# Token experts in 128-column blocks with paired half contractions, in an eight-core vision tower on Trainium2

## Chip, cores and metric

The kernel runs as one program on all 8 cores of one Trainium2 chip (trn2; cores 0 to 3 are one die, 4 to 7 the other). Each core has eight of the 64 images; nothing is exchanged. The metric is the device time of the slowest core, in microseconds (us).

## What is computed

An image of 224 x 224 becomes 196 tokens of 192 values (patches of 16 x 16 times a matrix). Two layers follow, each an attention-like part and a feed-forward part, all in fp32. The part that is changed here is the feed-forward of the first layer, a mixture of four experts in which each token takes one, the one with the largest logit. In the reference every expert is computed for every token, and a one-hot choice selects:

```python
logits = jnp.einsum('bsd,de->bse', x, router_w) + router_b
idx = jnp.argmax(jax.nn.softmax(logits, axis=-1), axis=-1)
dispatch = jax.nn.one_hot(idx, 4, dtype=x.dtype)
h = jnp.einsum('bsd,edh->besh', x, w1) + b1[None, :, None, :]
h = jax.nn.gelu(h, approximate=False)
y = jnp.einsum('besh,ehd->besd', h, w2) + b2[None, :, None, :]
out = jnp.einsum('besd,bse->bsd', y, dispatch) + x      # x is the layer-normed h; then h = h + out
```

Before it stands a test-time-training attention (TTT): a gradient of a small inner weight is taken per image, the weight is updated (new_w1), the queries go through it (zbar), the result is normalised per head (zb) and projected out. After it come a causal attention with 12 heads and a soft mixture of 64 experts; both are untouched.

## The kernel before, in words

All five engines have their programs written out by hand, with semaphores between them; every engine takes its instructions in the order in which they stand. The token loop (`token_stages`) runs a pipeline over the images: in step s, image f = s is embedded, normalised and projected (early part), image m = s - 1 goes through the gradient, zbar and the output projection (late part), and image n = s - 2 through the token experts. Each engine has a `body(f, m, n)` with its own order. Steps 2 to 7 carry experts for images 0 to 5; images 6 and 7 are done after the loop in an order written out between pieces of the next attention.

An image's 196 tokens stand as two tiles (t) of 98 on the partitions, or transposed, as 96 rows of the 192 dimensions in two chunks (c) by 196 tokens. Biases are a 97th row of ones in the transposed operand. On TensorE (PE), before:

- `m_turn_x` (L505, its four transposes at L91) turns the normalised tokens; ScalarE (ACT) copies them out of PSUM as m_xnT (L691). `router` (L516) makes 98 x 4 logits per tile.
- `hidden(n, e)` (L527), for each of four experts: 2 output chunks x 2 contraction chunks of 97 and 96 rows, each 196 columns; ACT applies gelu to all 392 columns at once (L696).
- `output(n, e)` (L541), for each expert: 2 tiles x 2 contraction chunks, 192 columns, always into the bank YB, so each waits until the expert before was added (y_used).

VectorE (DVE) reads the logits (L882), makes the choice in eight small operations (`choose`, L887 to L897), adds x and the residual (`residuals`, L876), and adds each expert's output times its column of the choice (`add_expert`, L908).

The late part of image m runs through the same engines: PE `gradient` (L472), DVE `new_w1` (L835 to L842), PE `zbar` (L482), ACT `zbar_squares` (L681), DVE `zbar_variance` (L775, L777), GpSimd (POOL) `zbar_root` (a power, L332), DVE `normalise_zbar` (writes zb, L853), PE `turn_zb` (L91) and `project_out` (L495 to L501), DVE `add_residual` and the next layernorm. The early part's `project_z` (L440, 384 columns) and `project_kl` (L440, 204 columns) stand between them, and its own root (`z_root`) follows zbar_root on POOL. `project_q` (L462) opens a step on PE. The order of a step on PE before:

```python
project_q(m); embed(f, (0,)); m_turn_x(n); embed(f, (1,))
router(n); hidden(n, 0); hidden(n, 1)
gradient(m); output(n, 0); turn_x(f); hidden(n, 2)
zbar(m); project_z(f); output(n, 1); hidden(n, 3); output(n, 2)
project_kl(f); turn_zb(m); project_out(m); output(n, 3)
```

The late soft experts (L2247, L2253, L2278) are already built in the way that the change brings to the token experts: a contraction of 128 (L2247) and one of 64 whose two halves, on partitions 0 to 63 and 64 to 127, belong to two experts and are issued in turn (L2253).

Of the kernel before, what the change touches and what calls it, by code (L numbers as in the profile page):

```python
# [8 lines left out]
ALU = mybir.AluOpType  # L9
# [12 lines left out]
TT = 2  # L22
# [74 lines left out]
FIRST = 0  # L97

# [27 lines left out]
def token_stages(nc, a, H, ident, ps, attention, slots_dram, attention_memory, late, out):  # L126
# [9 lines left out]
    MOE_STEPS = 12  # L136
    memory = ExitStack()
# [11 lines left out]
    def part(name):  # L149
# [17 lines left out]
    moe = sb("moe", [DP + 1, DC * EXPERTS * (2 * D + 1)])  # L167
    w_1, w_2 = (moe[:, x * DC * EXPERTS * D:(x + 1) * DC * EXPERTS * D].rearrange("p (c e d) -> p c e d", c=DC, e=EXPERTS)
                for x in range(2))
    w_r = moe[:, 2 * DC * EXPERTS * D:].rearrange("p (c e) -> p c e", c=DC)  # L170
# [30 lines left out]
    m_xnT = sb("m_xnT", [DP + 1, DC, TOKENS])  # L201
# [8 lines left out]
    hidT = [sb(f"hidT{e}", [DP + 1, DC, TOKENS]) for e in range(EXPERTS)]  # L210
# [80 lines left out]
    def _(sp):  # L291
# [5 lines left out]
        load_rows(sp, moe, a["moe"], moe_in)  # L297
# [9 lines left out]
        sp.wait_ge(y_used, EXPERTS * IMAGES)  # L307
# [88 lines left out]
    def _(pe):  # L396
# [108 lines left out]
        def m_turn_x(n):  # L505

            pe.wait_ge(m_xn_done, n.n + 1)
            transposes_pe(nc, m_xn, YB, ident, m_xnT_psum)

        def router(n):  # L510

            pe.wait_ge(m_xnT_done, n.n + 1)
            for t in range(TT):
                for c in range(DC):
                    K = DP + 1 - c
                    mm = nc.tensor.matmul(YB[0:TP, t * EXPERTS:(t + 1) * EXPERTS], m_xnT[0:K, c, t * TP:(t + 1) * TP],  # L516
                                          w_r[0:K, c], start=c == 0, stop=c == 1)
            mm.then_inc(logits_psum, 1)

        def hidden(n, e):  # L520

            if e >= 2:
                pe.wait_ge(gelu_done, n.n * 4 + (e - 1))
            for o in range(DC):
                for c in range(DC):
                    K = DP + 1 - c
                    mm = nc.tensor.matmul(HB[e % 2][0:DP, o * TOKENS:(o + 1) * TOKENS], w_1[0:K, c, e, o * DP:(o + 1) * DP],  # L527
                                          m_xnT[0:K, c], start=c == 0, stop=c == 1)
            mm.then_inc(hid_psum, 1)

        def output(n, e):

            pe.wait_ge(gelu_done, n.n * 4 + (e + 1))
            if e == 0:
                pe.wait_ge(logits_read, n.n + 1)
            else:
                pe.wait_ge(y_used, n.n * 4 + e)
            for t in range(TT):
                for c in range(DC):
                    K = DP + 1 - c  # L540
                    mm = nc.tensor.matmul(YB[0:TP, t * D:(t + 1) * D], hidT[e][0:K, c, t * TP:(t + 1) * TP],  # L541
                                          w_2[0:K, c, e], start=c == 0, stop=c == 1)
            mm.then_inc(y_psum, 1)

        def body(f, m, n):
# [50 lines left out]
        output(before, 1)
        hidden(before, 3)
        output(before, 2)
        turn_zb(last)
        att.turn_qk(0)  # L600
        project_out(last)
        output(before, 3)
# [5 lines left out]
        router(last)  # L608
        hidden(last, 0)
        hidden(last, 1)  # L610
        att.turn_x(1)
        att.turn_scores(0, 0)
        hidden(last, 2)
        att.scores(0, 1)
        hidden(last, 3)
        output(last, 0)
        att.project_v(1)
        att.values(0, 0)
        output(last, 1)
        att.turn_scores(0, 1)  # L620
        output(last, 2)
# [3 lines left out]
        output(last, 3)  # L625
        att.turn_scores(0, 2)
        att.scores(0, 3)
        pe.wait_ge(y_used, EXPERTS * IMAGES)
# [11 lines left out]
    def _(act):  # L640
# [47 lines left out]
        def m_xnT_out(n):  # L688

            act.wait_ge(m_xnT_psum, n.n + 1)  # L690
            nc.scalar.copy(flat(m_xnT[0:DP]), YB[0:DP, 0:DC * TOKENS]).then_inc(m_xnT_done, 1)  # L691

        def gelu(n, e):

            act.wait_ge(hid_psum, n.n * 4 + (e + 1))
            nc.scalar.activation(flat(hidT[e][0:DP]), HB[e % 2][0:DP, 0:DC * TOKENS], ACT.Gelu).then_inc(gelu_done, 1)  # L696

        def body(f, m, n):
# [1905 lines left out]
```

## Time and profile before

| | |
|---|---|
| median of 3 runs | 763.74 us (762.76 to 763.9) |
| the profiled execution | 763.0 us, span of its slowest core 760.8 us |
| spans of the eight cores | 751.9 to 760.8 us |
| mean granted TensorE clock of the cores | 0.942 to 0.958 |
| PE busy | 690.4 us, 91% of the span |
| DVE / ACT / POOL busy | 454.1 / 311.9 / 172.9 us |
| token loop with its tail | about the first 280 us of the span |

The profile is one execution, taken on the slowest core. PE records are matmuls (an fp32 matmul leaves two records, a transpose one), and since they are pipelined, a record lasts longer than the distance to the next; where a cost is wanted, the distance between starts is read. The granted clock is a share of TensorE's full clock: 1.00 is 2.4 GHz, 0.50 is 1.2 GHz.

### The profile page before, as it was taken

To read this page: it belongs to the slowest core of one execution; us is meant where nothing else is said; L and a number is where in the kernel's file an instruction comes from. 1 tells how busy PE (TensorE), PEld (TensorE's weight loads), DVE (VectorE), ACT (ScalarE), POOL (GpSimd) and SP (SyncE) were. 2 spreads that over 40 slices of the span, in tenths; PEclk is the share of its full clock that TensorE was granted. 3 is DMA by queue.
4 is the path that set the end of the run, shared out by engine and by line. 5 is a ranking of instruction groups with operands and counts; after the bars stand their busy time and mean duration, and the time that the engine had idled before them with its cause. 6 is when DMAs were issued, how large, how long until landed. Compare 5 with 4: busy or idle time off the path is not lost.

```text
span 760.8 us, 13595 instructions; the slowest of 8 cores (751.9 to 760.8 us)
## 1 busy us (share of the span) xinstructions
PE 690.4 (91%) x5160; PEld 603.7 (79%) x5160; DVE 454.1 (60%) x1416; ACT 311.9 (41%) x854; POOL 172.9 (23%) x174
## 2 busy tenths in 40 slices
PE   4587999999988989999999999987889989999995
PEld 3456887888887767888878788776879989999995
DVE  5347567665776455888888888768553323423326
ACT  1132333343331633666666666575433323132211
POOL 2342653554342000111111111011100111001112
PEclk9867998999999877999999999999779999999999
DMA  8300000000000045000101010110675999999422
GB/s 196 69 1 11 12 1 12 12 1 1 0 2 0 1 144 179 2 32 12 43 1 44 1 43 2 43 42 1 183 233 142 273 277 310 299 291 300 102 63 64
DMA packets 44858, 65.50 MB, mean 86 GB/s; under 512 B 2641, under 2 KB 35191, under 8 KB 44504
## 3 DMA queue, kind: packets, MB, share of 16 engines
q1 hardware_dynamic: 35210, 58.19, 26.7%
q10 hardware_dynamic: 9584, 6.45, 4.2%
q8 instruction: 41, 0.67, 0.4%
q14 instruction: 23, 0.19, 0.1%
HBM read 50.84 MB, written 7.50 MB: 77 GB/s over the span
## 4 chain that ended last, share of the span: by engine, by line
PE 64%; DVE 19%; DMA 5%; POOL 4%; ACT 4%; issue 3%; SPq 0%; POOLq 0%; DVEq 0%; ACTq 0%
PE psum L2278 7%; PE psum L2247 5%; PE psum L2287 5%; PE psum L1553 5%; PE psum L440 5%; PE psum L1409 4%; PE psum L527 4%; PE psum L1599 4%; DMA expw_x<-slots 3%; PE psum L541 3%; PE psum L2253 3%; PE psum L1479 2%; PE psum L1466 2%; ACT ad_weights L1699 2%; PE psum L91 2%
## 5 line engine op out<-in xcount | busy, mean ns | idle before, releaser
L2356 ACT ACTIVATE exp_hid<-psum,expw_vectors 128x128 f32<-128x128 f32 x192 | 51.4, 399 | 111.2 <-PE psum L2253 111.2
L1699 ACT ACTIVATE ad_weights<-psum,ad_npk 98x98 f32<-98x98 f32 x192 | 56.2, 397 | 30.0 <-DVE ad_npk L1845 29.9
L1355 POOL TENSOR_TENSOR ad_s_rstd<-ad_s_veps,ad_mhalf 128x2 f32<-128x2 f32 x32 | 22.6, 707 | 178.9 <-DVE ad_s_veps L1939 178.9
L2211 POOL TENSOR_TENSOR exp_y_tile<-exp_y_tile,exp_b 128x768 f32<-128x768 f32 x14 | 23.2, 1680 | 153.7 <-DMA exp_y_tile<-exp_y 153.7
L527 PE MATMUL psum<-tm_m_xnT,tm_moe 97*96 97x196 f32 (+1 forms) x256 | 54.2, 365 | 0.0
L2396 DVE COPY exp_y<-psum 128x384 f32<-128x384 f32 x32 | 17.9, 558 | 60.6 <-PE psum L2278 60.6
L1553 PE MATMUL psum<-ad_d_xnT,ad_phi 96*128 96x196 f32 x256 | 52.5, 352 | 0.6 <-ACT ad_d_xnT L1726 0.6
L1599 PE MATMUL psum<-ad_d_xn,ad_d_weights 98*128 98x193 f32 x256 | 49.5, 336 | 1.6 <-ACT ad_slot_in L1746 1.6
L541 PE MATMUL psum<-tm_moe,tm_hidT 97*98 97x192 f32 (+1 forms) x256 | 47.5, 327 | 1.1 <-DVE tm_logits L882 1.1
L527 PEld LDWEIGHTS psum<-tm_m_xnT,tm_moe 97*96 97x96 f32 (+1 forms) x256 | 45.3, 182 | 2.7 <-issue 0.3
L332 POOL TENSOR_TENSOR tm_zrstd<-tm_zvar,tm_mhalf 98x24 f32<-98x24 f32 x8 | 33.3, 4162 | 60.3 <-DVE tm_zvar L777 60.3
L2287 PE MATMUL psum<-exp_y_tile,mix_weights 128*98 128x193 f32 x256 | 46.3, 330 | 0.7 <-DVE exp_acc L2413 0.7
L1599 PEld LDWEIGHTS psum<-ad_d_xn,ad_d_weights 98*128 98x128 f32 x256 | 42.2, 192 | 5.7 <-issue 4.4
L1553 PEld LDWEIGHTS psum<-ad_d_xnT,ad_phi 96*128 96x128 f32 x256 | 44.7, 201 | 2.1 <-ACT ad_d_xnT L1726 0.8
L2278 PE MATMUL psum<-expw_w,exp_hid 128*128 128x192 f32 x264 | 46.1, 328 | 0.0
L541 PEld LDWEIGHTS psum<-tm_moe,tm_hidT 97*98 97x98 f32 (+1 forms) x256 | 41.6, 166 | 4.7 <-issue 4.5
L440 PE MATMUL psum<-tm_w_in,tm_xnT 96*98 96x384 f32 (+3 forms) x128 | 43.1, 492 | 2.1 <-DVEq L976 2.1
L2278 PEld LDWEIGHTS psum<-expw_w,exp_hid 128*128 128x128 f32 x264 | 43.2, 190 | 0.5
L2287 PEld LDWEIGHTS psum<-exp_y_tile,mix_weights 128*98 128x98 f32 x256 | 41.0, 165 | 2.3 <-issue 1.0
L1842 DVE TENSOR_REDUCE ad_peak<-psum 98x9 f32<-98x882 f32 x32 | 34.4, 1074 | 8.3 <-PE psum L1470 8.3
L1409 PE MATMUL psum<-ad_w_in,ad_xnT 96*98 96x192 f32 (+3 forms) x128 | 38.1, 432 | 0.0
L1746 ACT ACTIVATE ad_slot_in<-psum,ad_s_shift,ad_s_rstd 128x192 f32<-128x192 f32 x64 | 29.7, 526 | 19.9 <-POOL ad_s_shift L1369 19.9
(247 smaller groups left out, 1482.4 us busy)
## 6 DMA issues: line engine op xcount, KB each, us to landing
expw_w<-in_soft_w SPq DMA_DIRECT2D x23, 1152.0 KB, 14.8
exp_w<-in_soft_w SPq DMA_DIRECT2D x9, 1152.0 KB, 13.1
expw_x<-slots SPq DMA_DIRECT2D x16, 384.0 KB, 12.9
exp_y_tile<-exp_y ACTq DMA_DIRECT2D x64, 96.0 KB, 7.9
slots<-ad_slot_in SPq DMA_DIRECT2D x7, 768.0 KB, 3.2
tm_xp<-in_patches SPq DMA_DIRECT2D x8, 196.0 KB, 2.6
out<-exp_acc SPq DMA_DIRECT2D x8, 147.0 KB
tm_moe<-in_moe SPq DMA_DIRECT2D x1, 1155.0 KB
```

Source lines behind the costliest of these rows:

```text
L440: mm = nc.tensor.matmul(o, xnT[f.b][0:K, c, t * TP:(t + 1) * TP], w_in[0:K, c, lo:hi], start=c == 0, stop=c == 1)
L527: mm = nc.tensor.matmul(HB[e % 2][0:DP, o * TOKENS:(o + 1) * TOKENS], w_1[0:K, c, e, o * DP:(o + 1) * DP], m_xnT[0:K, c], start=c == 0, st ...
L541: mm = nc.tensor.matmul(YB[0:TP, t * D:(t + 1) * D], hidT[e][0:K, c, t * TP:(t + 1) * TP], w_2[0:K, c, e], start=c == 0, stop=c == 1)
L1409: mm = nc.tensor.matmul(o, xnT[0:K, c, t * TP:(t + 1) * TP], w_in[0:K, c, lo:hi], start=c == 0, stop=c == 1)
L1553: mm = nc.tensor.matmul(ps[0:128, cols_bank(n, q), s * TOKENS:(s + 1) * TOKENS], phi[:, c, (2 * q + s) * 128:(2 * q + s + 1) * 128], d_xnT ...
L1599: mm = nc.tensor.matmul(ps[0:128, sums_bank(n, q), s * (D + 1):(s + 1) * (D + 1)], d_weights[q % 2][:, t, s * 128:(s + 1) * 128], d_xn[n % ...
L1699: ins = nc.scalar.activation(weights[:, j, columns], ps[0:TP, j, columns], ACT.Exp, bias=npk[:, h, t:t + 1])
L1842: nc.vector.tensor_reduce(peak[:, group, 2:2 + CAUSAL // TP], ps[0:TP, 0:GH, 0:CAUSAL].rearrange("p h (b k) -> p h b k", k=TP), AX_X, ALU. ...
L2247: nc.tensor.matmul(out_at(m, e), w_1[k % W1_BUFS][:, e, m * 128:(m + 1) * 128], xT_a[k % 2][:, e], start=m == 0, stop=False, skip_group_ch ...
L2278: mm = nc.tensor.matmul(ps[0:ROWS, bank, parity * D:(parity + 1) * D], hid[k % 2][:, m, e], w_2[k % W2_BUFS][:, e, m], start=m == 0, stop= ...
L2287: mm = nc.tensor.matmul(ps[0:TP, bank, t * (D + 1):(t + 1) * (D + 1)], mix_weights[:, n, tile, tokens], y_tile[tile % Y_BUFS][:, n], start ...
L2356: ins = nc.scalar.activation(hid[k % 2][:, m, e], ps[0:128, HIDS[e], m * ROWS:(m + 1) * ROWS], ACT.Gelu, bias=b_1[:, k * GE + e, m:m + 1])
```

## The change

The 4 x 192 inner columns of the four experts become 6 blocks of 128: blocks 0, 2, 3, 5 hold the first 128 of an expert's columns, blocks 1 and 4 the last 64 of two experts each. The contraction over 192 dimensions is split into 128 and 64, and the 64-row halves of two blocks are issued as a pair on the two halves of the partitions. The first bias moves from the row of ones into gelu's bias operand, the router's bias into the DVE operation that reads the logits, and the second bias is added once per image through a matmul of the transposed choice (4 x 196) with the four biases. Outputs of two experts are made at a time, in two banks. The order on all engines is rewritten for it.

```diff
 # TensorE
+def hidden_pairs(pairs):
+    for i in pairs:
+        for half in range(2):
+            rows = slice(half * KB, (half + 1) * KB)
+            nc.tensor.matmul(block_out(2 * i + half), w_1b[rows, i], m_xnT[rows, 1], start=i % 2 == 0, stop=False, ...)
+def hidden_blocks(blocks):
+    for b in blocks:
+        mm = nc.tensor.matmul(block_out(b), w_1a[:, b], m_xnT[:, 0], start=False, stop=True, ...)
+    mm.then_inc(hid_psum, 1)
+def router_hidden(n):
+    pe.wait_ge(m_xnT_done, 2 * n.n + 1)
...
+    hidden_pairs((0, 1)); hidden_blocks((0, 2)); hidden_blocks((1, 3))
+def last_hidden(n):
+    pe.wait_ge(gelu_done, n.n * BLOCKS + 4)
+    hidden_pairs((2,)); hidden_blocks((4,)); hidden_blocks((5,))
+def turn_chosen(n):
+    pe.wait_ge(moe_steps, n.n * MOE_STEPS + CHOSEN_STEPS)
+    pe.wait_ge(logits_read, n.n + 1)
+    for t in range(TT):
+        mm = nc.tensor.transpose(YB[0:EXPERTS, t * TP:(t + 1) * TP], chosen[:, t], ident[0:TP, 0:TP])
+    mm.then_inc(logits_psum, 1)
+def bias(n):
+    pe.wait_ge(m_xnT_done, 2 * n.n + 2)
+    pe.wait_ge(gelu_done, n.n * BLOCKS + 5)
+    for t in range(TT):
+        mm = nc.tensor.matmul(HB[0][0:TP, t * D:(t + 1) * D], chosenT[:, t * TP:(t + 1) * TP], moe_part["b_2"][0:EXPERTS], ...)
+    mm.then_inc(y_psum, 1)
+def outputs(n, pair):
+    if pair == 0:
+        pe.wait_ge(gelu_done, n.n * BLOCKS + 6)
+        pe.wait_ge(y_used, n.n * Y_USES + 1)
     else:
+        pe.wait_ge(y_used, n.n * Y_USES + 2)
+    shared = (1, 4)[pair]
+    places = ((YB, WHOLE[2 * pair]), (HB[1 - pair], WHOLE[2 * pair + 1]))
+    for out, b in places:
+        for t in range(TT):
+            nc.tensor.matmul(out[0:TP, t * D:(t + 1) * D], hidT[:, b, t * TP:(t + 1) * TP], w_2[:, b], ...)
+    for t in range(TT):
+        for half, (out, b) in enumerate(places):
+            rows = slice(half * KB, (half + 1) * KB)
+            mm = nc.tensor.matmul(out[0:TP, t * D:(t + 1) * D], hidT[rows, shared, t * TP:(t + 1) * TP], w_2[rows, shared], ...)
+    mm.then_inc(y_psum, 1)

 # TensorE, body(f, m, n); m_turn_x has two transposes more
-            router(n); hidden(n, 0); hidden(n, 1)
+            router_hidden(n)
             gradient(m)
-            output(n, 0)
+            last_hidden(n)
             turn_x(f)
-            hidden(n, 2)
             zbar(m)
+            turn_chosen(n)
             project_z(f)
-            output(n, 1); hidden(n, 3); output(n, 2)
+            bias(n)
+            turn_zb(m)
+            outputs(n, 0)
+            project_out(m)
+            outputs(n, 1)
             project_kl(f)
-            turn_zb(m); project_out(m); output(n, 3)

 # ScalarE, body
-            gelu(n, 0); gelu(n, 1)
+            gelu(n, 1, (0, 2)); gelu(n, 2, (1, 3)); gelu(n, 3, (4,)); gelu(n, 4, (5,))
             xnT_out(f)
-            gelu(n, 2)
             zbar_squares(m)
+            chosenT_out(n)
             z_out(f)
-            gelu(n, 3)

 # VectorE, body
             new_w1(m, late); choose(n, moe); residuals(n, moe)
-            add_expert(n, 0, moe)
             zbar_variance(m, late); z_variance(f, early)
-            add_expert(n, 1, moe)
+            add_bias(n, moe)
             normalise_zbar(m)
-            add_expert(n, 2, moe)
+            add_expert(n, 0); add_expert(n, 1)
             add_residual(m); m_layernorm(m, moe_own[m.n])
-            add_expert(n, 3, moe)
+            add_expert(n, 2); add_expert(n, 3)

 # SyncE: one load of [128, 2518] for two of [97, 3080] in rows of 96 and 1
-        load_rows(sp, moe, a["moe"], moe_in)
+        sp.dma_start(moe[:], a["moe"]).then_inc(moe_in, 16)
```

The five memsets of the rows of ones in m_xnT and hidT go, and the code that lays the weights out on the host side is rewritten. In the tail, images 6 and 7 get the same new functions between the pieces of attention; for image 6 the order is zbar, turn_chosen, one attention projection, bias, turn_zb, outputs 0, turn_qk, project_out, outputs 1.

## Rows read from the trace of the kernel before

**Rows 1.** One step: us, busy (x) of PE, PEld, DVE, ACT, POOL; clock, DMA.
```profile
190.90:215.70 24.80, 23.76 (x151) 21.07 (x150) 16.09 (x57) 9.36 (x19) 11.90 (x7) 1.00 0.00 1
```

**Rows 2.** Timeline of PE, the same step; columns: start us, us, engine, line, op.
```profile
190.94 1.50 PE L462 MATMUL psum<-tm_xnT,tm_ttt_weights 97*96 97x196 f32 x8
...
202.79 0.85 PE L482 MATMUL psum<-tm_w_1n,tm_qT 97*98 97x96 f32 x8
203.48 2.75 PE L440 MATMUL psum<-tm_w_in,tm_xnT 97*98 97x384 f32 x8
206.07 1.47 PE L541 MATMUL psum<-tm_moe,tm_hidT 97*98 97x192 f32 x8
207.38 1.50 PE L527 MATMUL psum<-tm_m_xnT,tm_moe 97*96 97x196 f32 x8
208.72 1.47 PE L541 MATMUL psum<-tm_moe,tm_hidT 97*98 97x192 f32 x8
210.03 1.55 PE L440 MATMUL psum<-tm_w_in,tm_xnT 97*98 97x204 f32 x8
211.41 0.50 PE L91 MATMUL psum<-ident,tm_zb 98*96 98x98 f32 x4
...
215.67 1.50 PE L462 MATMUL psum<-tm_xnT,tm_ttt_weights 97*96 97x196 f32 x8
```

**Rows 3.** Timeline of DVE and POOL, the same step; in brackets idle time before.
```profile
192.10 0.61 DVE L802 TENSOR_TENSOR tm_xh<-tm_zt,tm_grstd 98x192 f32<-98x192 f32 x2
...
202.11 0.36 DVE L842 TENSOR_TENSOR tm_w_1n<-tm_ttt_weights,tm_gc 97x192 f32<-97x192 f32 x1
...
203.84 0.55 DVE L876 TENSOR_TENSOR tm_acc<-h,tm_m_xn 98x384 f32<-98x384 f32 x1
...
204.51 0.74 DVE L908 SCALAR_TENSOR_TENSOR tm_acc<-psum,tm_chosen,tm_acc 98x192 f32<-98x192 f32 x2
...
205.17 0.54 DVE L775 TENSOR_REDUCE tm_zvar<-tm_zsq 98x24 f32<-98x384 f32 x1
...
206.00 4.16 POOL L332 TENSOR_TENSOR tm_zrstd<-tm_zvar,tm_mhalf 98x24 f32<-98x24 f32 x1 [5.68 <-DVE tm_zvar L777]
...
210.20 0.56 DVE L853 TENSOR_TENSOR tm_zb<-psum,tm_zrstd 98x384 f32<-98x384 f32 x1 [1.87 <-POOL tm_zrstd L332]
```

**Rows 4.** Chain that ended last, in the late experts; columns: start us, us, what.
```profile
640.06 2.68 PE psum L2247 x24
642.74 1.54 PE psum L2253 x24
644.28 1.48 PE psum L2287 x8
...
647.71 1.31 PE psum L2287 x8
```

**Rows 5.** Timeline of DVE, a preparation piece in an earlier step.
```profile
123.96 1.22 DVE L1300 TENSOR_TENSOR ad_phi<-ad_phi,ad_phi_sum 96x1024 f32<-96x1024 f32 x1
```

**Rows 6.** Busy time by engine, step 4 on core 0, then on core 1.
```profile
113.14:141.46 28.32, 26.56 (x151) 23.78 (x150) 17.60 (x58) 9.36 (x19) 13.43 (x8) 0.88 0.03 8
...
109.67:136.15 26.48, 23.77 (x150) 20.91 (x149) 17.37 (x58) 9.36 (x19) 13.42 (x8) 1.00 0.03 9
```

**Rows 7.** The same view: core 0 four stretches, then core 6 two.
```profile
118.90:122.30 3.40, 3.40 (x13) 2.96 (x13) 2.94 (x10) 1.64 (x2) 0.28 (x1) 0.50 0.22 64
122.30:125.70 3.40, 3.40 (x16) 3.14 (x15) 2.10 (x6) 0.50 (x2) 0.70 (x1) 0.50 0.00 0
217.20:219.30 2.10, 0.00 (x0) 0.00 (x0) 2.02 (x10) 0.48 (x1) 1.67 (x3) 1.00 0.00 0
219.30:222.00 2.70, 2.69 (x17) 2.05 (x18) 2.63 (x7) 1.76 (x2) 1.28 (x2) 1.00 0.00 0
...
213.70:215.70 2.00, 0.00 (x0) 0.00 (x0) 1.92 (x10) 0.48 (x1) 1.57 (x3) 1.00 0.00 0
216.60:220.00 3.40, 3.40 (x11) 2.22 (x10) 3.30 (x7) 1.56 (x2) 1.06 (x1) 0.50 0.00 0
```

More of the change, by code:

```diff
@@ L209, in token_stages @@
     left = sb("left", [TP, TT])
[L210 removed]
+    hidT = sb("hidT", [128, BLOCKS, TOKENS])
+    chosenT = sb("chosenT", [EXPERTS, TOKENS])
     acc = sb("acc", [TP, TT, D])
@@ L520, in hidden @@
[L520 to L535, printed above, removed]
-            else:
-                pe.wait_ge(y_used, n.n * 4 + e)
+                a_at, b_at = (slice(c * TOKENS + t * TP, c * TOKENS + (t + 1) * TP) for c in range(2))
@@ L538, in output @@
             for t in range(TT):
[L539 to L542, printed above, removed]
+                for half, (out, b) in enumerate(places):
+                    rows = slice(half * KB, (half + 1) * KB)
+                    mm = nc.tensor.matmul(out[0:TP, t * D:(t + 1) * D], hidT[rows, shared, t * TP:(t + 1) * TP], w_2[rows, shared],
+                                          start=False, stop=True, skip_group_check=True)
@@ L607, in _ @@
         m_turn_x(last)
-        router(last)
-        hidden(last, 0)
-        hidden(last, 1)
+        router_hidden(last)
         att.turn_x(1)
         att.turn_scores(0, 0)
-        hidden(last, 2)
+        last_hidden(last)
         att.scores(0, 1)
-        hidden(last, 3)
-        output(last, 0)
+        turn_chosen(last)
         att.project_v(1)
         att.values(0, 0)
-        output(last, 1)
+        bias(last)
         att.turn_scores(0, 1)
-        output(last, 2)
+        outputs(last, 0)
         att.scores(0, 2)
@@ L624, in _ @@
         att.project_qk(1, 0)
-        output(last, 3)
+        outputs(last, 1)
         att.turn_scores(0, 2)
         att.scores(0, 3)
-        pe.wait_ge(y_used, EXPERTS * IMAGES)
+        pe.wait_ge(y_used, Y_USES * IMAGES)
         att.project_qk(1, 1)
@@ L690, in m_xnT_out, with gelu, chosenT_out @@
             act.wait_ge(m_xnT_psum, n.n + 1)
[L691 to L696, printed above, removed]
+            nc.scalar.copy(flat(m_xnT[:]), YB[:, 0:2 * TOKENS]).then_inc(m_xnT_done, 1)
+        def gelu(n, ready, blocks):
+            act.wait_ge(hid_psum, n.n * HIDDEN_PARTS + ready)
+            for b in blocks:
+                nc.scalar.activation(hidT[:, b], HB[b % 2][:, b // 2 % 2 * TOKENS:(b // 2 % 2 + 1) * TOKENS], ACT.Gelu,
+                                     bias=moe_part["b_1"][:, b:b + 1]).then_inc(gelu_done, 1)
+        def chosenT_out(n):
+            act.wait_ge(logits_psum, 2 * n.n + 2)
+            nc.scalar.copy(chosenT[:], YB[0:EXPERTS, 0:TOKENS]).then_inc(m_xnT_done, 1)
         def body(f, m, n):
@@ L763, in _ @@
     def _(dve):
-        for rows in (xnT[0], xnT[1], qT, m_xnT, *hidT):
+        for rows in (xnT[0], xnT[1], qT):
             nc.vector.memset(rows[DP:DP + 1], 1.0)
@@ L996, in _ @@
         residuals(before, moe)
-        add_expert(before, 0, moe)
         att.rotate_terms(0, 1)
@@ L1000, in _ @@
         att.rotate_terms(0, 0)
-        add_expert(before, 1, moe)
+        add_bias(before, moe)
         normalise_zbar(last)
         att.rotate_sums(0)
-        add_expert(before, 2, moe)
+        add_expert(before, 0)
+        add_expert(before, 1)
         att.qkT_half(0)
@@ L1007, in _ @@
         m_layernorm(last, moe_own[last.n])
-        add_expert(before, 3, moe)
+        add_expert(before, 2)
+        add_expert(before, 3)
         att.qkT_last()
```

191 lines of the change are left out of this document (124 added, 67 removed).

## The prediction, made before the change was timed

> **What bounds the kernel now.** I read first the stretch of one step of the token loop, split by engine: TensorE (PE) is busy 23.76 of 24.80 us at granted clock 1.00, VectorE (DVE) 16.09, ScalarE (ACT) 9.36, GpSimd (POOL) 11.90 [rows 1]. So PE looks like the bound. Then the PE timeline of that step: project_q starts at 190.94 and again at 215.67, a period of 24.73 us, and what matters is what stands between zbar (202.79) and turn_zb (211.41): project_z, output 1, hidden 3, output 2 and project_kl, back to back [rows 2]. Third, DVE and POOL in the same step: a second chain runs beside PE. It goes from x_hat (192.10) through the gradient to new_w1 (ends 202.47), and after zbar on PE through its squares to the variance (DVE 205.17), the root on POOL (4.16 us) and the normalised zbar (zb, DVE, 210.20 to 210.76) [rows 3]. PE reaches turn_zb at 211.41, so this chain has 0.65 us to spare. The expert matmuls are what covers it.
>
> **What the change removes and adds on PE.** Durations are those of the one profiled execution. An fp32 matmul is two records, so a row marked x8 is four matmuls. A hidden (the first of the two groups between 207.38 and 210.03) takes 1.33 us (0.167 a record), an output 1.31 (207.38 - 206.07; 0.164 a record) [rows 2]. Before, an image has four of each: 4 x 1.33 + 4 x 1.31 = 10.56 us. After:
> - hidden: 6 matmuls of contraction 128 = 12 records x 0.167 = 2.00 us, and 6 of contraction 64, in three pairs;
> - outputs: 8 of contraction 128 = 16 records x 0.164 = 2.62 us, and 8 of contraction 64, in four pairs;
> - the bias by the turned choice: 4 records x 0.164 = 0.66 us;
> - four transposes more (two of m_xn, two of the choice), each priced like a 96-column record of zbar (0.69 / 8 = 0.086): 0.34 us.
>
> The pairs have a row here, since the late experts are built the same way: 24 whole records take 2.68 us, 24 paired half records 1.54 us, and the group right after needs 1.48 us where the same eight records need 1.31 elsewhere [rows 4]. Two halves side by side are thus 24 x 0.056 = 1.34 us, plus 0.20 to get in and 0.17 to get out: a pair block costs half the whole records plus 0.37 us. Hidden has two blocks here, 12 x 0.083 + 0.74 = 1.74 us; outputs two, 16 x 0.082 + 0.74 = 2.05 us. After: 2.00 + 1.74 + 2.62 + 2.05 + 0.66 + 0.34 = 9.41 us. PE work falls by 1.15 us an image, 9.2 us over eight.
>
> The Trainium skill, TensorEngine Tiling (Array Packing), Theoretical Speedup, gives up to 2x for a contraction of 64; the row above pays 0.37 us a block beyond that. By the page alone four blocks would be 1.48 us cheaper an image, half of it on the path below, and my time would be 4 us lower. The same page, Key Properties, says that a change of tiling mode drains the engine, which those 0.37 us agree with.
>
> **What it moves.** The order on PE after zbar becomes: turn_chosen, project_z, bias, turn_zb, outputs 0, project_out, outputs 1, project_kl. PE takes its queue in order, so two waits are new.
> - turn_chosen waits for the eight small DVE operations of the choice, which stand behind new_w1 (202.47) and end where the residuals begin, at 203.84 [rows 3]; zbar has left PE at 203.48 [rows 2]. Some 0.4 to 0.9 us; behind it stands project_z, and z_variance waits for that.
> - turn_zb waits for zb. Cover left between zbar and turn_zb: 0.17 + 2.59 (project_z) + 0.66 = 3.4 us, where it was 7.93 (203.48 to 211.41) [rows 2]. Behind it stand all outputs, project_out and project_kl.
>
> zbar itself comes no earlier: x_hat to new_w1 is the same DVE work in the same order; gradient, turn_x and zbar now wait on PE where hidden 1, output 0 and hidden 2 stood. On DVE add_expert 0 leaves the chain (0.66 us, 205.17 - 204.51), add_bias (0.56, as the DVE line at 210.20) comes in while POOL holds the root, so costs nothing; without that cover 0.56 us a step. Six gelus of 196 columns for four of 392, and a small copy, lie on ACT, busy 9.36 of 24.80 [rows 1]: nothing. The weights come in one DMA instead of two on SP's queue, ahead of the attention weights there and long before the first use of either, and five DVE memsets go while the first patches are still loading: nothing either way.
>
> Path of one step, from x_hat to the next x_hat: to new_w1 202.47 - 192.10 = 10.37; choice and residuals 1.92 (to 204.39, after which 204.51 begins); variance 0.83 with its hand-overs (205.17 to 206.00); root and zb 4.76 (206.00 to 210.76) [rows 3]; hand-over and turn_zb 0.39; outputs 0: 8 x 0.164 + 1.03 = 2.34; project_out, 16 records x 0.164 = 2.61; outputs 1: 2.34; hand-over and two add_experts 0.2 + 2 x 0.74 = 1.68. Sum 27.2 us, against 24.73: **+2.5 us a step**, with PE idle for over 5 us of it. It holds for the three last of the six steps that carry experts. In the earlier ones a preparation piece of DVE (1.22 us [rows 5]) sits in the same path, and they take 26.48 us where the clock holds [rows 6]: 27.2 + 1.2 = 28.4, +1.9 each; the first has a longer piece and I take the same. Six steps: 3 x 2.5 + 3 x 1.9 = 13.2 us. In the tail, image 6 meets the same wait (with less cover) and image 7, between attention work, keeps the 1.15 us; I set the tail at 0, bounds -2 and +3.
>
> **The clock.** These waits cost a second time if the granted clock falls. At the end of the loop PE is idle for 2.0 to 2.1 us on cores 0 and 6 alike; on core 0 the clock stayed at 1.00, on core 6 it was 0.50 (1.2 for 2.4 GHz) soon after [rows 7]. In the middle of the loop core 0 had a mean clock of 0.88 in a step of 28.32 us where core 1, at 1.00, took 26.48: a fall cost 1.84 us [rows 6]. From gradient's end to turn_zb, some 10.7 us, PE will have 5.9 us of work and one idle piece of 2.6 to 2.7 us, in every such step. I expect one fall a step: 6 x 1.84 = 11.0 us. Bounds: 0 (it never falls) and 3.4 us a step, 20 in all (the half clock of 118.9 to 125.7 [rows 7] laid over the outputs and project_out, half of 6.8 us lost).
>
> **Sum.** 13.2 + 11.0 + 0 = 24.2 us on the profiled execution's 763.0 (span 760.8): 787.2; the median stands 0.7 above, so **788**.
>
> **Rivals.**
> - Waits, but the clock holds (core 0's row at 217.20 speaks for it, core 6's against): 763.7 + 13.2 = 777.
> - PE is the bound and the waits are absorbed: only the 9.2 us of saved work count, 754.5, faster than before. For it speaks PE's 23.76 of 24.80 us; against it the POOL root, which DVE already waits for before 210.20. It decides at turn_zb: if zb is ready when bias ends, this case holds; it is late by 6.6 - 3.4 - hand-overs, over 2 us.
> - The halves don't overlap in these shapes (196 and 192 columns, not 128): each block costs its whole records, 2.62 for 2.34 in outputs, +0.56 a step on the path and more idle elsewhere; with the falls some 795 to 803.
> - It evens out: saved work in the tail and in the early steps pays for the waits: 763.7.
>
> **How the numbers follow.** Waits and falls 0.55 (bounds 777 to 800, mostly 783 to 796); waits alone 0.20; PE bound 0.12; no overlap 0.08; even 0.05. The range 770 to 805 takes in the first, second and fourth, with their bounds, 0.8 in all. A measurement tells about 0.2% from no change: faster 0.13 (PE bound and a little of the even case), same 0.03, slower 0.84.
>
> **What would show it.** Right: the step from project_q to project_q at 27 us or more, a PE wait of 2 us or more at turn_zb released by zb, DVE or POOL on the chain of waits in the token loop, L440-like lines at half clock after it; pair records starting two at a time; total PE work in a step about 1.1 us less. Wrong: steps of 23 to 24 us with turn_zb waiting under 0.5 us, or a shorter POOL root.

## The result, and the profile after

The changed kernel takes 794.49 us (793.88 to 795.59) where the kernel before took 763.25 us beside it: ratio 1.0411, 95% interval 1.0393 to 1.0429, 31.2 us slower. Ratios and medians below belong to runs on one chip side by side, and leave out the disturbed ones, in which the cores of a die show a lower granted clock than the others (the profile of "halves on the same rows", 825.86 us, is of such a run). A fall below is a drop of the granted clock from 1.00 to 0.50.

Step 7 of the token loop on core 6, the view of [rows 1] (us, busy time and count of PE, PEld, DVE, ACT, POOL, granted clock, DMA); the second line is a stretch within it:

```profile
212.06:241.66 29.60, 25.64 (x149) 20.11 (x148) 16.67 (x58) 9.86 (x22) 11.90 (x7) 0.88 0.00 1
229.00:235.80 6.80, 5.79 (x23) 4.52 (x24) 1.30 (x3) 1.76 (x2) 4.49 (x2) 0.50 0.01 4
```

The step has grown from 24.73 to 29.6 us, PE is no longer busy for the whole of it, and for 6.8 us its clock is at 0.50. PE's timeline of that step answers to [rows 2]:

```profile
212.06 1.50 PE L474 MATMUL psum<-tm_xnT,tm_ttt_weights 97*96 97x196 f32 x8
...
216.09 0.91 PE L536 MATMUL psum<-tm_m_xnT,tm_moe 64*128 64x196 f32 x7
216.93 1.59 PE L542 MATMUL psum<-tm_m_xnT,tm_moe 128*128 128x196 f32 x8
...
222.57 0.93 PE L494 MATMUL psum<-tm_w_1n,tm_qT 97*98 97x96 f32 x8 [0.90 <-DVE tm_w_1n L904]
224.04 0.33 PE L573 MATMUL psum<-ident,tm_chosen 98*4 98x98 f32 x2 [0.53 <-DVE tm_chosen L957]
224.20 2.75 PE L452 MATMUL psum<-tm_w_in,tm_xnT 97*98 97x384 f32 x8
226.88 0.89 PE L581 MATMUL psum<-tm_moe,tm_chosenT 4*98 4x192 f32 x4
230.01 0.89 PE L91 MATMUL psum<-ident,tm_zb 98*96 98x98 f32 x4 [2.24 <-DVE tm_zb L915]
230.69 2.77 PE L596 MATMUL psum<-tm_moe,tm_hidT 128*98 128x192 f32 x8
233.39 1.60 PE L601 MATMUL psum<-tm_moe,tm_hidT 64*98 64x192 f32 x8
...
238.01 1.47 PE L596 MATMUL psum<-tm_moe,tm_hidT 128*98 128x192 f32 x8
239.41 0.90 PE L601 MATMUL psum<-tm_moe,tm_hidT 64*98 64x192 f32 x8
240.23 1.63 PE L452 MATMUL psum<-tm_w_in,tm_xnT 97*98 97x204 f32 x8
241.70 0.50 PE L474 MATMUL psum<-tm_xnT,tm_ttt_weights 97*96 97x196 f32 x2
```

Three waits of half a microsecond or more stand between gradient and turn_zb: 0.90, 0.53 and 2.24 us. Behind the last one the first pair of outputs (L596, L601) runs at half clock, 4.23 us from 230.69 to 234.92, where the second pair takes 2.22 us from 238.01 to 240.23 at full clock. What PE waits for is the chain of [rows 3], in DVE's and POOL's timelines:

```profile
225.20 4.16 POOL L344 TENSOR_TENSOR tm_zrstd<-tm_zvar,tm_mhalf 98x24 f32<-98x24 f32 x1 [4.83 <-DVE tm_zvar L839]
...
228.25 0.55 DVE L967 TENSOR_TENSOR tm_acc<-tm_acc,psum 98x384 f32<-98x384 f32 x1
229.40 0.56 DVE L915 TENSOR_TENSOR tm_zb<-psum,tm_zrstd 98x384 f32<-98x384 f32 x1 [0.60 <-POOL tm_zrstd L344]
```

The root takes its 4.16 us as before; add_bias (L967) is over before the root is.

The best summary is the length of the seven steps, from one project_q to the next, as means over the eight cores of each profile (experiments included, their names are explained below):

| kernel | 1 | 2 | 3 | 4 | 5 | 6 | 7 | sum | time, us |
|---|---|---|---|---|---|---|---|---|---|
| before | 27.5 | 30.0 | 26.7 | 27.3 | 24.7 | 24.7 | 24.7 | 185.6 | 763.25 |
| after | 30.9 | 35.8 | 30.8 | 30.7 | 29.4 | 28.8 | 29.3 | 215.7 | 794.49 |
| outputs first | 31.0 | 34.9 | 27.9 | 27.4 | 24.6 | 26.3 | 24.6 | 196.8 | 774.38 |
| project_kl back | 27.6 | 32.8 | 32.4 | 33.6 | 27.5 | 27.2 | 27.7 | 208.8 | 790.82 |
| fillers, 6.7 us | 30.8 | 35.3 | 30.1 | 30.1 | 29.5 | 29.5 | 29.5 | 214.7 | 795.30 |
| fillers, 3.0 us | 30.8 | 32.9 | 29.1 | 28.0 | 26.9 | 26.9 | 26.9 | 201.6 | 780.41 |
| halves in turn | 30.9 | 35.6 | 30.9 | 30.8 | 29.6 | 28.7 | 29.5 | 216.0 | 794.20 |
| halves on the same rows | 30.9 | 37.3 | 34.1 | 35.6 | 28.8 | 32.0 | 31.9 | 230.6 | 835.28 |
| PE order | 27.5 | 33.7 | 27.4 | 27.2 | 24.6 | 24.6 | 24.6 | 189.6 | 766.16 |
| PE and DVE order | 27.5 | 31.4 | 24.8 | 25.0 | 22.9 | 22.9 | 22.9 | 177.4 | 754.91 |
| piece late | 29.2 | 30.5 | 30.3 | 30.6 | 28.5 | 29.6 | 28.5 | 207.2 | 784.00 |
| PE, DVE order, piece late | 25.4 | 28.7 | 24.3 | 24.5 | 22.9 | 22.9 | 22.9 | 171.6 | 747.65 |
| before, DVE order | 27.3 | 29.5 | 25.3 | 26.2 | 23.8 | 23.8 | 23.8 | 179.8 | 759.57 |
| before, DVE order, piece late | 25.5 | 30.7 | 24.1 | 26.8 | 23.8 | 23.8 | 23.8 | 178.6 | 755.19 |

Of the 31.2 us, 30.1 lie in these seven steps (215.7 - 185.6). From the start of the last project_q to the first hidden matmul of the late experts (L2247, after the change L2319) it is 345.2 us before and 346.3 after, as means over the cores, of which single ones lie between 340 and 350.

### The profile page after: what moved, and what is told of

Read it like the earlier page. It is cut to its first block, busy times and chain, and to the rows that moved or that the text cites. A ratio compares the mean times of both kernels' runs of the same rounds, so it can differ in the third digit from the quotient of the medians.

```text
span 792.6 us, 13606 instructions; the slowest of 8 cores (781.4 to 792.6 us)
## 1 busy us (share of the span) xinstructions
PE 698.0 (88%) x5160; PEld 590.1 (74%) x5160; DVE 457.0 (58%) x1419; ACT 315.6 (40%) x878; POOL 173.2 (22%) x174
## 4 chain that ended last, share of the span: by engine, by line
PE 62%; DVE 21%; DMA 5%; POOL 5%; ACT 4%; issue 3%; SPq 0%; POOLq 0%; ACTq 0%; DVEq 0%
PE psum L2350 7%; PE psum L2359 6%; PE psum L2319 5%; PE psum L1625 5%; PE psum L1481 4%; PE psum L596 4%; PE psum L1671 4%; DMA expw_x<-slots 3%; PE psum L452 3%; PE psum L2325 3%; PE psum L1551 2%; PE psum L1538 2%; PE psum L601 2%; POOL tm_zrstd L344 2%; ACT ad_weights L1771 2%
## 5 line engine op out<-in xcount | busy, mean ns | idle before, releaser
L452 PE MATMUL psum<-tm_w_in,tm_xnT 96*98 96x384 f32 (+3 forms) x128 | 45.7, 511 | 2.1 <-DVEq L1046 2.1
L977 DVE SCALAR_TENSOR_TENSOR tm_acc<-psum,tm_chosen,tm_acc 98x192 f32<-98x192 f32 x48 | 17.8, 413 | 38.3 <-PE psum L601 38.0
L1551 PE MATMUL psum<-ident,ad_weights 98*98 98x98 f32 x288 | 35.1, 257 | 3.7 <-ACT ad_weights L1771 2.0
L344 POOL TENSOR_TENSOR tm_grstd<-tm_gvar,tm_mhalf 98x24 f32<-98x24 f32 x8 | 33.3, 4164 | 19.8 <-DVE tm_gvar L839 19.8
L452 PEld LDWEIGHTS psum<-tm_w_in,tm_xnT 96*98 96x98 f32 (+1 forms) x128 | 24.2, 199 | 17.9 <-issue 15.1
## 6 DMA issues: line engine op xcount, KB each, us to landing
expw_x<-slots SPq DMA_DIRECT2D x16, 384.0 KB, 13.2
```

The lines of the kernel that those rows point to most:

```text
L344: nc.gpsimd.tensor_tensor(out[:], x[:], mhalf[:, 0:x.shape[1]], ALU.pow).then_inc(done, 1)
L452: mm = nc.tensor.matmul(o, xnT[f.b][0:K, c, t * TP:(t + 1) * TP], w_in[0:K, c, lo:hi], start=c == 0, stop=c == 1)
L1551: mm = nc.tensor.transpose(ps[0:TP, j, columns], weights[:, j, columns], ident[0:TP, 0:TP])
```

## Experiments

**Outputs first.** The first pair of outputs ahead of turn_zb, in the loop:

```diff
-            if m is not None: turn_zb(m)
             if n is not None: outputs(n, 0)
+            if m is not None: turn_zb(m)
...
-                pe.wait_ge(y_used, n.n * Y_USES + 1)
```

> The changed kernel with outputs(n, 0) moved from behind turn_zb to ahead of it in the tower's steps, and without its wait on the bias addition, which guards nothing that it writes. Theory (the loss is cover that was taken away at turn_zb, and the clock that falls in the gap): the first pair of outputs, 2.2 us, fills the 2.2 us that TensorE waits at turn_zb, the wait there falls from 2.2 to under 0.4 us in steps 5 to 7, and the chain from zb to the residual loses the outputs that stood in it; steps 5 to 7 take 24.8 to 26.5 us each instead of 28.6 to 29.8, step 1 stays at 30.5 to 31.5; time 772 to 782. Rival (TensorE's own work is now longer than the step, or the halves do not overlap): the order costs nothing, steps stay above 28 us, time 790 to 797.

774.38 us, ratio 1.0140 (1.0119 to 1.0161): 20 of the 31 us come back. PE's timeline, step 7, core 6:

```profile
212.57 0.89 PE L581 MATMUL psum<-tm_moe,tm_chosenT 4*98 4x192 f32 x4
213.39 1.54 PE L595 MATMUL psum<-tm_moe,tm_hidT 128*98 128x192 f32 x8
214.86 0.90 PE L600 MATMUL psum<-tm_moe,tm_hidT 64*98 64x192 f32 x8
215.70 0.54 PE L91 MATMUL psum<-ident,tm_zb 98*96 98x98 f32 x4
```

turn_zb follows without a wait, and steps 5 and 7 are as long as before the change. So the loss there is the place of turn_zb, and not the experts' new form. Step 6 keeps a fall (granted clock 0.94 over the step, 26.3 us).

**project_kl back**, alone, ahead of turn_zb:

```diff
+            if f is not None: project_kl(f)
             if m is not None: turn_zb(m)
...
-            if f is not None: project_kl(f)
```

> The changed kernel with project_kl alone put back ahead of turn_zb. Theory: step 1 falls from 30.8 to 27.3 to 27.8 us (there project_kl was the only thing that covered the wait for zb, and it ran at the end at half clock); in steps 5 to 7 the wait at turn_zb shrinks from 2.2 to 0.5 to 1.0 us, but the outputs still stand between turn_zb and project_out, so that a step cannot go under 27.2 us; it takes 27.2 to 28.5; time 784 to 790. Rival (the wait itself is the loss, whatever fills it): every step gets back 1.6 us and the clock, steps 5 to 7 under 26.5, time under 780.

790.82 us, ratio 1.0364 (1.0344 to 1.0384), just above the expectation. Step 1 falls to 27.6 us as expected, and the wait at turn_zb in step 6 of core 6 is 0.68 us (2.24 above). On the six cores (all but 0 and 4) whose clock held, steps 5 to 7 take 26.9 us each, where the expectation had 27.2 as the least: the length of the chain without a fall. What was not foreseen is steps 3 and 4, which got longer, 32.4 and 33.6 us, with the clock at 0.50 for 13.7 us at a stretch; why it stays low so long there is open. Step 7 of core 6, then the stretch in its step 4:

```profile
205.10:232.00 26.90, 23.34 (x150) 18.06 (x148) 16.69 (x57) 9.86 (x22) 11.89 (x8) 1.00 0.00 1
131.90:145.60 13.70, 13.32 (x36) 8.33 (x36) 3.15 (x9) 4.38 (x11) 8.33 (x2) 0.50 0.00 0
```

**Fillers.** Matmuls without use, in the places where PE waits, so that its clock does not fall while the order stays (the second run has 2, 1 and 6 for 5, 3 and 12):

```diff
+            if n is not None: filler(n, YB, 5)
             if m is not None: zbar(m)
+            if n is not None: filler(n, YB, 3)
             if n is not None: turn_chosen(n)
...
             if n is not None: bias(n)
+            if n is not None: filler(n, QX, 12)
             if m is not None: turn_zb(m)
```

> The changed kernel with 20 matmuls of 0.167 us added in each step whose results nobody reads (196 columns, contraction 128, into a bank that is free at that place): 5 ahead of zbar, 3 ahead of turn_chosen, 12 ahead of turn_zb, as many as fit in the time in which TensorE waits there. The order and the waits are those of the changed kernel. Theory (in each step the clock falls after these gaps, and this is what lies between the 27.2 us of the chain and the 28.6 to 29.8 us measured): the granted clock stays at 0.97 or above in steps 5 to 7, they take 27.0 to 27.6 us each; time 784 to 790, although TensorE has 3.3 us more work in each step. Rival (the whole loss is waiting; the clock falls in time that nobody needs): steps stay at 28.6 to 30 us, time 793 to 799. Second rival (TensorE's work is the bound): each step gets longer by up to 3.3 us, time 805 to 815.

795.30 us, ratio 1.0425 (1.0408 to 1.0443), which looks like the first rival. The stretch of step 7, core 0, says that it is not:

```profile
209.00:238.50 29.50, 29.20 (x189) 24.65 (x190) 16.81 (x58) 9.87 (x22) 11.94 (x8) 1.00 0.01 1
```

The clock holds, but PE is busy for 29.20 of 29.50 us: each of these fp32 matmuls is two records, the fillers were twice as long as meant, and PE had become the bound. So the expectation missed, and the run can't price the clock; it was made again at half the number.

> The run with fillers again, at half their number, since one such matmul showed as two records and took 0.34 us, so that the fillers had been 6.7 us in each step instead of 3.3 and filled it to the end: 2 ahead of zbar, 1 ahead of turn_chosen, 6 ahead of turn_zb, 3.0 us in all. Order and waits are those of the changed kernel. Theory (between the chain's own length and the measured 28.4 to 29.8 us stands the clock that falls after the gaps; the chain's own length was seen as 26.9 us in the run with project_kl put back, where steps 5 to 7 ran without a fall): no half-clock stretch in steps 5 to 7, 26.8 to 27.4 us each; time 782 to 789. Rival (the wait alone is the loss): steps stay at 28.4 to 30 us, time 792 to 797.

780.41 us, ratio 1.0226 (1.0208 to 1.0244), a little under the expectation. Steps 5 to 7 on core 0, with 18 records of useless work (3.0 us) in each:

```profile
143.50:170.40 26.90, 26.10 (x167) 20.75 (x166) 16.68 (x57) 9.86 (x22) 11.91 (x7) 1.00 0.03 8
170.40:197.30 26.90, 26.09 (x167) 20.79 (x166) 16.68 (x58) 9.86 (x22) 11.91 (x7) 1.00 0.00 1
197.30:224.20 26.90, 26.09 (x167) 20.78 (x166) 16.68 (x58) 9.86 (x22) 11.91 (x7) 1.00 0.01 2
```

26.9 us again, the length seen in the run before, and on all cores. Doing 3.0 us more in each of six steps makes the kernel 14.1 us faster (794.49 - 780.41): so much of the loss is the clock. It is not quite all of its price: in step 2 the clock still falls (0.90 to 0.95 over the step), and in step 3 on six cores (0.94). The rival that the wait alone is the loss falls.

**Halves in turn, and halves on the same rows.** Does a half on rows 64 to 127 run beside one on rows 0 to 63? The first run issues the halves one after the other, in the outputs too:

```diff
-            for i in pairs:
-                for half in range(2):
+            for half in range(2):
+                for i in pairs:
```

> The changed kernel with the paired halves issued one after the other: all matmuls on rows 0 to 63, then all on rows 64 to 127, in the hidden pairs and in the paired outputs; the same matmuls, data and waits. Theory (a half issued beside the other half overlaps it, and an image's pairs save some 1.6 us by it): the four hidden pairs of the first group go from 0.84 (7 to 8 records) to 1.3 to 1.5 us, a block of paired outputs from 0.90 to 1.4 to 1.6 us; some 0.5 to 1 us of that lies in the chain behind zb in each step, the rest in TensorE's waits; time 798 to 806. Rival (no overlap takes place, the short blocks are a matter of the records): the blocks keep their length, time 793 to 796.

The second keeps the order of the changed kernel and puts both halves on the same rows, again in the outputs too:

```diff
-                    rows = slice(half * KB, (half + 1) * KB)
+                    rows = slice(0, KB)
```

> The changed kernel with both halves of every pair, hidden and output, on rows 0 to 63: as many matmuls of the same shape, but none of them on rows 64 to 127. It computes the first half's product twice and leaves the second half's out. Theory (a half on the upper rows runs beside one on the lower rows): without it the eight records of the first hidden pairs take 1.3 to 1.5 us instead of 0.84, the four of the last 0.67 instead of 0.53, the eight of a block of paired outputs 1.3 to 1.5 instead of 0.82; 1.8 to 2.2 us more work for TensorE in each step, about 1 us of it in the chain behind zb; time 798 to 808. Rival (a contraction of 64 is short by itself, on whichever rows): the blocks keep 0.84, 0.53 and 0.82 us, time 793 to 796.

The first changed nothing: 794.20 us, ratio 1.0413 (1.0396 to 1.0431). The second took 835.28 us, ratio 1.0943 (1.0918 to 1.0967); its runs scatter from 825.86 to 884.15 us. PE's timeline of the first run (step 7, core 6), then of the second (core 1, from the end of step 4):

```profile
214.97 0.93 PE L536 MATMUL psum<-tm_m_xnT,tm_moe 64*128 64x196 f32 x8
215.83 1.59 PE L542 MATMUL psum<-tm_m_xnT,tm_moe 128*128 128x196 f32 x8
```

```profile
155.61 1.54 PE L601 MATMUL psum<-tm_moe,tm_hidT 64*98 64x192 f32 x8
157.08 1.63 PE L452 MATMUL psum<-tm_w_in,tm_xnT 97*98 97x204 f32 x8
162.58 1.57 PE L536 MATMUL psum<-tm_m_xnT,tm_moe 64*128 64x196 f32 x8
164.08 1.59 PE L542 MATMUL psum<-tm_m_xnT,tm_moe 128*128 128x196 f32 x8
...
166.50 0.93 PE L536 MATMUL psum<-tm_m_xnT,tm_moe 64*128 64x196 f32 x4
167.36 0.93 PE L542 MATMUL psum<-tm_m_xnT,tm_moe 128*128 128x196 f32 x4
```

Read the start of the next group, not the duration: 8 half records take 0.86 us on two halves of the rows (215.83 - 214.97) and 1.50 on one; a block of outputs 0.82 (240.23 - 239.41, above) and 1.47. So the halves do overlap, and by their rows alone; the order of issue of the four matmuls in a block does not matter, which is why the first run could not tell. Its edit did not take the overlap away, and the expectation for it was wrong. The Trainium skill, TensorEngine Tiling (Array Packing), Key Properties, says that tiles operate independently; the traces agree, 0.86 us for eight records with one half's matmuls first, and 0.84 for the last seven in turn (216.93 - 216.09, above).

The time of the second run is far over its expectation. Step 7 of its core 1, then step 4 of its core 2:

```profile
216.60:244.80 28.20, 24.88 (x150) 20.60 (x149) 16.71 (x58) 9.77 (x22) 11.90 (x7) 1.00 0.00 1
129.30:166.70 37.40, 34.06 (x150) 26.36 (x149) 17.87 (x59) 9.77 (x22) 11.93 (x7) 0.73 0.02 6
```

Where the clock holds (cores 1, 3 and 5, steps 5 and 7) a step takes 28.2 us, 1.3 more than the 26.9 of the chain, and two blocks of outputs at 1.47 for 0.82 us make 1.3. The rest goes with the clock: on the other five cores steps take up to 37.4 us, at 0.73. Why it stays low for so long there is open.

**PE order.** From here on the question is whether the order alone can be mended: outputs first, turn_chosen behind project_z, project_kl ahead of turn_zb in steps 0 and 1.

```diff
-            if n is not None: turn_chosen(n)
             if f is not None: project_z(f)
+            if n is not None: turn_chosen(n)
+            if n is None: project_kl(f)
...
-            if f is not None: project_kl(f)
+            if n is not None: project_kl(f)
```

> The run with the first outputs ahead of turn_zb, and two more steps of the order changed: turn_chosen stands behind project_z instead of ahead of it, and in steps 0 and 1, which have no experts, project_kl stands ahead of turn_zb as it did before the change. Theory: step 1 goes from 30.8 to 27.3 to 27.8 us; the wait for the choice, 0.5 us in each step, goes, and with it the falls that were left in steps 3 and 6 (28.0 and 26.3 us); steps 5 to 7 take 24.3 to 25.0 us; time 763 to 771. Rival (what step 1 gives back returns as a lower clock in step 2, which then takes over 37 us): 772 to 776.

766.16 us, ratio 1.0038 (1.0019 to 1.0058), as expected: steps 1 and 5 to 7 equal those of before, step 2 stays 3.7 us longer.

**DVE order**, on top of that; the last two additions of an image stand behind x_hat of the next step:

```diff
             if m is not None: x_hat(m)
+            if n is not None and n.n is not FIRST: add_expert(image(n.n - 1), 2)
+            if n is not None and n.n is not FIRST: add_expert(image(n.n - 1), 3)
             if n is not None: m_normalise(n)
-            if m is not None: coefficient(m, late)
             if m is not None: less_target(m)
+            if m is not None: coefficient(m, late)
...
-            if n is not None: add_expert(n, 2)
-            if n is not None: add_expert(n, 3)
```

> The order of the run before it, and on VectorE the last two add_experts of an image moved behind x_hat of the next step, with less_target ahead of coefficient. In the changed kernel the second pair of outputs ends 0.4 us after VectorE is ready for it, and x_hat, which starts the next step's chain, stands behind both additions. Theory: x_hat starts 1.5 to 2 us earlier, the two additions run while GpSimd multiplies xh by gamma2; steps 5 to 7 take 23.4 to 24.2 us, time 757 to 766, faster than the kernel before or level with it. Rival (m_normalise, now later, holds up router and hidden layers, and TensorE waits there and falls in clock): 766 to 775.

754.91 us, ratio 0.9902 (0.9866 to 0.9937), faster than the kernel before and than expected; steps 5 to 7 take 22.9 us for the 23.4 to 24.2 of the theory.

**Piece late**, in the changed kernel as it was: VectorE's preparation for the attention stage from ahead of new_w1 to behind zbar_variance.

```diff
-            for piece in PIECES.get(step, ()):
-                attention.prepare(dve, piece)
             if m is not None: new_w1(m, late)
...
             if m is not None: zbar_variance(m, late)
+            for piece in PIECES.get(step, ()):
+                attention.prepare(dve, piece)
```

> The changed kernel with VectorE's pieces of preparation for the attention stage (steps 1 to 4; 4.0 us in step 2, 1.2 us in steps 3 and 4) moved from ahead of new_w1 to behind zbar_variance, where VectorE waits 3 to 5 us for the squares of project_z. Theory (in steps 2 to 4 the piece delays new_w1 and so zbar, and the change took away what TensorE did in that time): the wait at zbar in step 2 falls from 4.1 us to under 1.2, step 2 from 35 to 36 us to 31 to 33, steps 3 and 4 from 30.7 to 28.5 to 30; steps 1 and 5 to 7 stay; time 785 to 790. Rival (step 2 is long because its predecessor ended at half clock, not by the piece): step 2 stays at 34 us or more, time 791 to 795.

784.00 us, ratio 1.0271 (1.0253 to 1.0288), a little under the expectation. PE's wait for new_w1 in step 2 of core 6 in the kernel before:

```profile
70.39 0.93 PE L482 MATMUL psum<-tm_w_1n,tm_qT 97*98 97x96 f32 x8 [0.88 <-DVE tm_w_1n L842]
```

Timeline of DVE and PE in that step of the changed kernel, then of PE with the piece late:

```profile
65.94 3.04 DVE L1364 TENSOR_REDUCE ad_phi_sum<-ad_slot_in 96x8 f32<-96x512 f32 x3
68.90 1.05 DVE L1364 TENSOR_REDUCE ad_phi_sum<-ad_d_weights 96x8 f32<-96x512 f32 x1
...
71.64 1.65 PE L494 MATMUL psum<-tm_w_1n,tm_qT 97*98 97x96 f32 x8 [4.09 <-DVE tm_w_1n L904]
```

```profile
64.59 0.93 PE L494 MATMUL psum<-tm_w_1n,tm_qT 97*98 97x96 f32 x8
...
72.92 0.89 PE L91 MATMUL psum<-ident,tm_zb 98*96 98x98 f32 x4 [3.13 <-DVE tm_zb L915]
```

The wait of 4.09 us is gone and step 2 falls from 35.8 to 30.5 us, more than expected, though turn_zb now waits 3.13 us there. Part of this is clock: on core 6 it had been at 0.50 from 68.5 us, within that wait, to 85.7, and with the piece late the clock of the whole step is 0.89 for 0.76. Two things went against the expectation. Steps 3 and 4 hardly move, with a clock of 0.88 to 0.89: where their 1.2 us went was not told apart. And step 1, which should have stayed, lost 1.7 us (29.2 for 30.9).

**Before with DVE's order, and everything together.** The first run is the kernel before with

```diff
             if m is not None: x_hat(m)
+            if n is not None and n.n is not FIRST: add_expert(image(n.n - 1), 3, moe_own[n.n - 1])
             if n is not None: m_normalise(n)
-            if m is not None: coefficient(m, late)
             if m is not None: less_target(m)
+            if m is not None: coefficient(m, late)
...
-            if n is not None: add_expert(n, 3, moe)
```

the second is the changed kernel with PE's and DVE's order and the late piece as above, the third the kernel before with the diff here and the late piece.

> The kernel before, with the order on VectorE that the fastest run so far has, as far as it has the same work: the last add_expert of an image behind x_hat of the next step, and less_target ahead of coefficient. Theory (what makes the reordered kernel fast is half this order and half TensorE's work, cut from 23.7 to 22.45 us in a step): TensorE's work becomes the bound, steps 5 to 7 take 23.7 to 24.2 us instead of 24.7, and not the 22.9 of the changed kernel with this order; time 756 to 762. Rival (the order on VectorE alone is the gain): steps 5 to 7 at 23.3 us or less, time under 756.

> Both orders together: the changed kernel with outputs ahead of turn_zb, turn_chosen behind project_z, project_kl ahead of turn_zb in steps 0 and 1, the last two add_experts behind x_hat, and VectorE's pieces of preparation behind zbar_variance. Theory: steps 5 to 7 stay at 22.9 us; step 2 goes from 30 to 33 us to 27 to 30, step 3 and 4 lose another 1 to 2 us together; time 745 to 752, over 1% faster than the kernel before. Rival (the pieces now hold up the variance of z in step 2 and the root behind it, and with it x_hat): step 3 starts later, time 754 to 758.

> The kernel before with both edits of VectorE's order, the last add_expert behind x_hat (with less_target ahead of coefficient) and the pieces of preparation behind zbar_variance: what the fastest run has, without the change itself. Theory (with this order TensorE's own work sets the step, 23.7 us before the change and 22.45 after it, so the change is worth some 0.9 us in each of steps 5 to 7 once its order fits): steps 5 to 7 at 23.8 us, steps 2 to 4 some 3 us shorter than in the run with the first of these edits alone; time 753 to 758, which is 4 to 10 us behind the changed kernel with the same order. Rival (the order on VectorE is the whole gain): 747 to 751, level with it.

The kernel before with DVE's order: 759.57 us, ratio 0.9955 (0.9937 to 0.9974), and with the piece late 755.19 us, 0.9890 (0.9872 to 0.9908). The changed kernel with all of it: 747.65 us, ratio 0.9803 (0.9776 to 0.9831), the fastest here. Step 6 on core 6, changed kernel with all of it, then the kernel before with its part of it:

```profile
170.70:193.60 22.90, 22.36 (x150) 18.38 (x149) 16.51 (x57) 9.63 (x22) 11.85 (x8) 1.00 0.00 1
```

```profile
181.20:205.00 23.80, 23.24 (x150) 21.09 (x149) 16.11 (x57) 9.34 (x19) 11.85 (x7) 1.00 0.00 1
```

Now PE is the bound in both, and in steps 5 to 7 the change is worth what it takes off PE, 0.88 us a step (23.24 - 22.36). Over the seven steps it is 7.0 us (178.6 - 171.6). Of these, 2.0 and 2.3 us lie in steps 2 and 4, where the clock falls on more cores of the kernel before: on its cores 0 to 2, where the clock held in step 4, that step takes 25.35 us for 24.51, 0.84 more. The rival that DVE's order is the whole gain falls, the two intervals lie apart. One part of the last expectation missed: in the kernel before, the late piece shortened step 1 (25.5 for 27.3 us) and not steps 2 to 4.

## Why the prediction was right, and where its terms were off

The forecast was 788.0 us (770 to 805), by waits and falls; 794.49 us came, by waits and falls, and by a third thing that it did not have. Its sum was 24.2 us, the seven steps lost 30.1. The short fillers, with which the clock holds in steps 4 to 7, gave back 14.1 us (215.7 - 201.6); 16.0 stay (201.6 - 185.6), 3.3 of them in step 1, which has no fillers, and 12.7 in steps 2 to 7.

- **The chain, +13.2 us forecast, 12.7 by this account.** In steps 5 to 7, 2.2 us each (26.9 - 24.7) for 2.5. Shown by two runs that share only this length. In steps 2 to 4 together 6.1 for 5.7, but unevenly: 2.9, 2.4 and 0.8, with falls of both kernels in them. Where the clock held on both sides, steps 3 and 4 took 28.05 us for 26.48 [rows 6], 1.6 each for 1.9. So the waits were priced a little high wherever they can be read alone, and that the sums lie so close is in part luck.
- **The clock, +11.0 us forecast, 14.1 measured**, within its bounds of 0 and 20. The row had priced one fall of 1.84 us a step; the fillers gave back 1.7 to 2.9 us in each of steps 2 to 7, and some of these had two stretches at half clock. This term was the one most mis-sized among those that were there. In step 7 the half clock lay on turn_zb, the first outputs and the start of project_out (229.00 to 235.80), and not on project_kl, one of the L440-like lines that were to show it.
- **Step 1, nothing forecast, +3.4 us measured.** The step that failed is "what it moves": of project_kl it told only that it now stands behind turn_zb, and took its cost from steps that carry experts. In step 1 no expert matmul stands there; project_kl was the cover. On core 6 turn_zb waits 0.22 us there before and 1.90 after, and the clock falls behind it, to 0.50 from 51.5 to 54.6 us:

```profile
50.74 0.54 PE L91 MATMUL psum<-ident,tm_zb 98*96 98x98 f32 x4 [0.22 <-DVE tm_zb L853]
```

```profile
50.32 0.55 PE L91 MATMUL psum<-ident,tm_zb 98*96 98x98 f32 x4 [1.90 <-DVE tm_zb L915]
```

Putting project_kl back gave 27.6 us for 30.9.

- **Step 2, +3.7 us forecast with its fall, +5.8 measured.** "The first has a longer piece and I take the same": hidden and output matmuls had covered that piece of DVE, and without them PE waits 4.09 us for new_w1, where it was 0.88, and the clock falls in that wait. With the piece late the step takes 30.5 us.
- **The waits by name** came: turn_chosen 0.53 us (0.4 to 0.9 forecast), turn_zb 2.24 (2.6 to 2.7 forecast), and 0.90 at zbar, which was told without a size; add_bias lay under the root at no cost.
- **PE's work.** Forecast 1.15 us less in a step, shown 0.88, by the two kernels that PE bounds. The pairs cost about what the row of the late experts [rows 4] said. A block takes half the whole records plus 0.16 to 0.20 us (0.82 - 8 x 0.082; 0.86 - 8 x 0.083), as the 0.20 to get in, and its neighbours get longer: the outputs ahead of it take 1.40 us (239.41 - 238.01) for 1.31 and project_kl behind it 1.47 (241.70 - 240.23) for 1.38 [rows 2], in all 0.34 us for the 0.37 priced (second outputs of step 7). Their 128 rows are not what makes those outputs longer: ten 128-row records of the first fillers take 1.66 us, 0.166 each, like the 0.167 of 97 rows. By the Trainium skill, TensorEngine Tiling (Array Packing), Theoretical Speedup, up to 2x; measured is 1.50 / 0.86 = 1.7. The bias was dearer: 0.82 us (213.39 - 212.57) for 0.66. That leaves some 0.1 us of the missing 0.27 without a name. On the path a pair of outputs cost 2.22 us at full clock for 2.34, which had the 0.17 behind it in.
- **The tail**, 0 forecast, +1.1 measured, within its bounds; the cores differ among themselves by more.
- **Rivals.** PE as the bound decided at turn_zb, as told: with outputs ahead of it steps 5 and 7 are back at 24.6 us, and when the chain is cut too, this rival's saving appears. No overlap was excluded by the rows run. Waits with a clock that holds would have been 780.41 us or a little less, by the fillers, for 777.

## What to carry to other kernels

Matmuls that are taken out of an engine's queue were also the cover of somebody else's wait: list, step by step and for the first steps too, what the waiting instruction has ahead of it in the new order, and put work that is ready ahead of it. Price a new wait twice where the granted clock can fall behind it; a run with useless matmuls in the gap tells the two prices apart, if they fit the gap. A cut on the busy engine shows only once the chain beside it is shorter than that engine's own work.

## What the runs showed of the hardware

Useless work made a kernel faster: 3.0 us of matmuls in each of six steps gave back 14.1 us. In step 7 of core 6 the half clock began at 229.0, while PE was in the last of its three waits. Half contractions overlap by their rows, in either order of issue: 0.86 us for eight records, 1.50 us on the same rows. A block of them also makes the groups beside it longer, by 0.09 us each for outputs and project_kl. The Trainium skill, TensorE: Matmul & The Clock Gate, Why this matters for your kernels, has a single matmul with a contraction of 32 take as long as one with 128, so that the gain is concurrency. For 64 rows the traces here agree in kind: eight records on the same rows take 1.50 us, no less than the 1.33 us of eight records of 97 rows [rows 2].
